# A fused attention and mixture-of-experts kernel: the attention stage put in another order, with the masks taken straight out of PSUM

## The chip, the cores and the metric

The kernel runs on one core of a Trainium2 chip. The metric is the device time of one execution in microseconds (us), as the median of three executions. A core has five engines that run side by side, each through its own list of instructions in order: TensorE (PE, matrix products; its weight loads are listed as PEld), VectorE (DVE), ScalarE (ACT), GpSimd (POOL) and SyncE (SP), which here only issues DMA transfers. They meet at semaphores: an instruction may wait until a semaphore has reached a count. Matrix products land in PSUM, which DVE and ACT read; all else lies in SBUF.

## What is computed

The reference has two layers on 16 batches of 256 tokens with 512 channels. The kernel's first stage does cross attention with 16 heads of 32 channels, with a squared ReLU in place of a softmax:

```python
scores = jnp.einsum('bqhd,bshd->bhqs', rq, rk) / sqrt(ADIM)
scores = jnp.where(mask[:, None, :, :], jnp.float32(-1e+32), scores)
t = jax.nn.relu(scores + nbias[0])
t = t * t
attn = t / (t.sum(-1, keepdims=True) + IEPS)
o = jnp.einsum('bhqs,bshd->bqhd', attn, rv).reshape(b, q, H * ADIM)
x = x + o @ Wo.T          # rq comes from the layer-normed x, rk and rv from the context
```

The second layer is a mixture of 16 experts (4 per token, chosen by a grouped gate) and a shared expert, on the layer-normed result. It is computed by two later stages that the change doesn't touch.

## The kernel before

All products of weights and activations are made of three float32r products: each operand is split into a high part (a cast, on ACT) and a low part (operand minus high part, on DVE or POOL), and `split_products` (L63) sums high times high, high times low and low times high.

`stage_attend` handles one batch per pass of a loop `body(i)`; the five engines each have a `body` of their own, and the order of its calls is written out by hand. In what follows, n = i + 1 is the next batch and j = i - 1 the last one. A batch has four chunks c of four heads.

- On PE: `scores(i, c)` (L344, 16 small products into PSUM banks 3 to 6, which all chunks share), `attend(i, c)` (L359, probabilities times values, and their sums), `o_unit(j, t)` (the output product of the batch before), `transposes(n, t)` (L295), `k_unit`, `q_unit`, `v_unit` (the projections of the next batch), `xn2t_unit`, `gate_unit` and `gate_sum` (the gate of the batch before).
- A chunk's way: `scores`, then ACT `relu` (L508: scale, bias, ReLU, out of PSUM into `probs`), DVE `apply_mask` (L699: minimum with `bound`, which is 0 where the mask shuts a key out and the largest float elsewhere), ACT `square` (L516), PE `attend`, DVE `divide` (L704, L706, L709), ACT `output_high` (L542), POOL `output_low` (L252). The next chunk's `scores` may overwrite the banks when `relu` has read them (semaphore `positive`). `o_unit(i, .)` waits for the last `output_low(i, 3)` (semaphore `o_low`).
- `make_bound(n)` on DVE (L685) makes `bound` from the byte mask `mask_t` of the next batch, once the DMA of that mask has landed (semaphore `mask_loaded`).
- Beside this, the weights of the 16 experts are split for the later stages, half an expert at a time, two halves per batch: load `expert_part`, ACT `expert_high` (L547), store, POOL `expert_low` (L247), store, load of the next half. Only one half is on the way at a time.
- POOL also makes the low part of the context, `context_low(n)` (L241), and the reciprocal standard deviations, `inverse_std` (L234, L237).
- SP issues every DMA of the stage in the order of its program, and each issue waits for its data: in `body(i)` the loads of x and context two batches ahead, the high and low store of the first half of expert i, the load of its second half, then `back_stores` (x1, the load of `x_res`, the normed rows, their transpose), then the next mask, then the second half's stores and the next load.

The last batch runs the same `body` with `more=False`, and with pieces of the shared expert in place of the next batch's work. After it come two stages: routing with the shared expert, and the experts.

## Time and profile before

| what | value |
|---|---|
| median of 3 executions | 1707.24 us (1706.79 to 1712.73) |
| the profiled execution's own time | 1712.07 us |
| its span on the core, first to last instruction | 1710.3 us |
| mean granted clock of TensorE | 0.987 of full speed |
| attention stage, from the first scores (39.00 us) to the last batch's output product (698.86 us) | 659.9 us |
| rest of the span | about 1050 us |

The profile lists for each engine the time in which it was busy, and for each instruction its start, its length and what it had waited for. A full clock of TensorE (1.00) is 2.4 GHz, a half clock (0.50) 1.2 GHz. One batch in the middle of the stage takes 40.3 us from its first scores to the next batch's first scores.

### The profile page before, as it was taken

What the parts mean: (1) busy time and instruction counts of PE and PEld (TensorE: products, weight loads), DVE (VectorE), ACT (ScalarE), POOL (GpSimd) and SP (SyncE); (2) the same over time, 40 slices, a digit from 0 to 9 for tenths busy, and PEclk for the clock granted to TensorE, in tenths of its full rate; (3) what the DMA queues carried; (4) which work ended last, traced back from release to release, by engine and by line L of the source; (5) the groups of instructions that cost most, each with busy time, mean ns of one, the idle gap of its engine ahead of it and who ended that gap; (6) DMA issues with size and microseconds to landing.
All of it is one profiled execution on the core that took longest, in us unless ns stands there. A gap on an engine that the chain in (4) does not pass through costs nothing.

```text
span 1710.3 us, 36217 instructions
## 1 busy us (share of the span) xinstructions
PE 1617.3 (95%) x11308; PEld 1314.5 (77%) x11309; DVE 1027.9 (60%) x1635; ACT 681.6 (40%) x1050; POOL 786.3 (46%) x752
## 2 busy tenths in 40 slices
PE   5899999999999996999999999999999999999996
PEld 5677777777777773889999977888878888878775
DVE  4677777777777777487767544444444444444443
ACT  3566666666666666311111122222222222222221
POOL 1344444444444433304861125755555555555553
PEclk9999999999999997999999999999999999999999
DMA  5365565555555554234222477977888777876664
GB/s 193 138 255 199 205 205 201 203 208 199 188 185 199 190 180 150 97 111 106 99 84 77 167 285 192 207 179 183 184 183 188 182 183 179 186 180 109 112 104 58
DMA packets 100269, 288.03 MB, mean 168 GB/s; under 512 B 14128, under 2 KB 16176, under 8 KB 99440
## 3 DMA queue, kind: packets, MB, share of 16 engines
q1 hardware_dynamic: 68176, 211.08, 35.0%
q0 software_dynamic: 32032, 76.16, 24.3%
q8 instruction: 35, 0.57, 0.1%
q14 instruction: 26, 0.21, 0.0%
HBM read 164.52 MB, written 122.68 MB: 168 GB/s over the span
## 4 chain that ended last, share of the span: by engine, by line
PE 65%; issue 11%; DVE 10%; POOL 7%; ACT 5%; DMA 2%; POOLq 0%; ACTq 0%; DVEq 0%; SPq 0%
PE banks L63 55%; PE banks L1410 3%; DVE probs L699 3%; POOL expert_part_low L247 3%; PE banks L359 2%; DMA out_rows<-result,row_of_place 2%; DVE rec L706 2%; POOL rstd L237 2%; PE banks L1433 2%; ACT probs L516 1%; ACT probs L508 1%; PE banks L344 1%; ACT expert_part_high L547 1%; POOL o_t L252 1%; POOL var_eps L234 1%
## 5 line engine op out<-in xcount | busy, mean ns | idle before, releaser
L63 PE MATMUL banks<-expert_weights,rows_t 128*128 x1716 | 464.8, 408 | 4.2 <-issue 2.0
L63 PEld LDWEIGHTS banks<-expert_weights,rows_t 128*128 128x128 f32 x1716 | 301.6, 188 | 61.4 <-issue 11.0
L1345 POOL DMA_INDIRECT out_rows<-result,row_of_place x143 | 227.8, 1593 | 181.9 <-DVE result L1538 130.4
L699 DVE TENSOR_TENSOR probs<-probs,bound 128x1024 f32<-128x1024 f32 x128 | 174.7, 1405 | 88.4 <-ACT probs L508 88.2
L63 PE MATMUL banks<-expert_weights,hidden_t 128*128 x858 | 221.7, 393 | 1.4 <-DVE hidden_t L1530 1.4
L1330 POOL DMA_INDIRECT rows<-xn_rows,token_of_place x143 | 150.7, 1054 | 130.5 <-DVE row_of_place L1290 57.0
L63 PE MATMUL banks<-shared_tokens_split,shared_w 128*128 128x256 f32 x1536 | 190.9, 285 | 1.6 <-DVE shared_tokens_split L921 1.6
L63 PEld LDWEIGHTS banks<-shared_tokens_split,shared_w 128*128 128x128 f32 x1536 | 188.1, 193 | 5.3 <-issue 2.2
L63 PEld LDWEIGHTS banks<-expert_weights,hidden_t 128*128 128x128 f32 x858 | 157.4, 188 | 42.7 <-issue 2.7
L1538 DVE TENSOR_SCALAR result<-banks,rows 128x512 f32<-128x512 f32 x143 | 107.4, 751 | 115.9 <-PE banks L63 111.7
L1486 ACT CAST rows_t<-banks 128x512 fp32r<-128x512 f32 x143 | 84.0, 587 | 197.2 <-PE banks L1410 196.9
L252 POOL TENSOR_TENSOR o_t<-o_all,o_t 128x256 fp32r<-128x256 f32 x64 | 47.7, 746 | 232.4 <-ACT o_t L542 232.4
L247 POOL TENSOR_TENSOR expert_part_low<-expert_part,expert_part_high 128x1536 fp32r<-128x1536 f32 x32 | 128.3, 4008 | 51.3 <-ACT expert_part_high L547 51.3
L1526 DVE TENSOR_TENSOR hidden<-banks,silu_g 128x256 f32<-128x256 f32 x143 | 60.7, 425 | 144.4 <-ACT silu_g L1496 144.4
L516 ACT ACTIVATE probs<-probs 128x1024 f32<-128x1024 f32 x128 | 132.5, 1065 | 28.7 <-DVE probs L699 26.4
L508 ACT ACTIVATE probs<-banks,nbias_all 128x1024 f32<-128x1024 f32 x128 | 135.8, 1113 | 14.2 <-PE banks L344 14.2
L1055 POOL TENSOR_SCALAR lane_hot<-lanes,lane_of 128x128 bf16<-128x128 f32 x128 | 93.1, 746 | 101.4 <-DVE block_of L1192 83.1
L1530 DVE TENSOR_TENSOR hidden_t<-banks,hidden_t 128x256 fp32r<-128x256 f32 x143 | 60.7, 425 | 105.7 <-ACT hidden_t L1491 105.7
L1491 ACT CAST hidden_t<-banks 128x256 fp32r<-128x256 f32 x143 | 53.4, 373 | 162.3 <-PE banks L1433 162.3
L1496 ACT ACTIVATE silu_g<-banks 128x256 f32<-128x256 f32 x143 | 55.0, 385 | 155.8 <-PE banks L63 155.8
L63 PE MATMUL banks<-ctx_t,wk 128*128 128x256 f32 x768 | 102.1, 290 | 14.0 <-DVE wk L748 11.2
L63 PEld LDWEIGHTS banks<-xn_t,wq 128*128 128x128 f32 x768 | 96.3, 196 | 23.6 <-issue 12.0
(187 smaller groups left out, 2439.3 us busy)
## 6 DMA issues: line engine op xcount, KB each, us to landing
expert_part<-in_w_experts SPq DMA_DIRECT2D x32, 768.0 KB, 6.5
weights_high<-expert_part_high SPq DMA_DIRECT2D x32, 768.0 KB, 3.3
weights_low<-expert_part_low SPq DMA_DIRECT2D x32, 768.0 KB, 4.0
expert_weights<-weights_high SPq DMA_DIRECT2D x16, 1536.0 KB, 9.8
expert_weights<-weights_low SPq DMA_DIRECT2D x16, 1536.0 KB, 14.0
ctx_in<-in_ctx_t SPq DMA_DIRECT2D x16, 512.0 KB, 4.0
x_in<-in_x SPq DMA_DIRECT2D x16, 512.0 KB, 6.1
x_res<-in_x SPq DMA_DIRECT2D x16, 512.0 KB, 7.7
```

The lines of the kernel that those rows point to most:

```text
L63: instruction = nc.tensor.matmul(out, left, right, start=(first and n == 0 and k == 0), stop=(last and n == len(pairs) - 1 and k == 2))
L247: nc.gpsimd.tensor_tensor(part_low[:], part[:], part_high[:].bitcast(F32), ALU.subtract).then_inc(part_low_ready, 1)
L252: nc.gpsimd.tensor_tensor(o_t[:, 1, c, :], o_all[:, c % 2, :], o_t[:, 0, c, :].bitcast(F32), ALU.subtract).then_inc(o_low, 1)
L508: nc.scalar.activation(probs[:, c % 2, heads, :, :].rearrange("p h t s -> p (h t s)"), sc[:, heads, :].rearrange("p h s -> p (h s)"), ACT. ...
L516: nc.scalar.activation(x, x, ACT.Square).then_inc(probs_ready, 1)
L699: nc.vector.tensor_tensor(x, x, allowed, ALU.min).then_inc(masked, 1)
L1055: nc.gpsimd.tensor_scalar(lane_hot[:, n % RING, :], lanes[:], lane_of[:, n // NT, n % NT:n % NT + 1], None, ALU.is_equal).then_inc(lane_ho ...
L1330: pool.indirect_dma_start(rows[:, b % TURNS, :], None, xn2_rows, bass.IndirectOffsetOnAxis(ap=plan["token"][:, b:b + 1], axis=0), bounds_c ...
L1345: pool.indirect_dma_start(T["out"], bass.IndirectOffsetOnAxis(ap=plan["row"][:, b:b + 1], axis=0), result[:, b % 4, :], None, bounds_check ...
L1486: nc.scalar.copy(rows_t[:, s, 0, :], rows_ps[s]).then_inc(rows_high, 1)
L1526: nc.vector.tensor_tensor(hidden[:, s, :], up_ps[:, s, F:2 * F], silu_g[:, s, :], ALU.mult).then_inc(hidden_ready, 1)
L1538: nc.vector.tensor_scalar(result[:, turn % 4, :], down_ps[:, turn % 2, :], rows[:, turn, bass.ds(D + expert, 1)], None, ALU.mult).then_inc ...
```

## The change

It does five things.

1. The ReLU step is gone. ACT scales the queries when it copies them out (`queries_out`); DVE's `apply_mask` reads the scores in PSUM itself and writes max(scores, -nbias) limited by `bound` (one SCALAR_TENSOR_TENSOR); ACT's `square` adds the bias. `bound` is now made by two instructions over all 512 columns, the second of which takes nbias off. `scores` waits for `masked` instead of `positive`.
2. The first chunk's scores and mask of a batch, `scores(n, 0)` and `apply_mask(n, 0)`, are done one place sooner: in the pass before, ahead of `attend(i, 3)` and `divide(i, 3)`. `make_bound(n)` comes ahead of them.
3. On POOL, each `expert_low` is put behind an `output_low`: the first half's behind `output_low(i, 0)`, the second half's behind `output_low(i, 2)`. ACT's `expert_high` of the second half follows `output_high(i, 2)`.
4. On PE and DVE some calls change places inside a batch (`xn2t_unit` ahead of `scores(i, 2)`, both `transposes` behind `o_unit`, and others).
5. The last batch has a `last_body` of its own on PE, ACT, DVE and POOL.

The order of SP's transfers isn't changed.

```diff
 # POOL
-        def body(i, back=True, next1=True, next2=True):
-            if next1:
-                context_low(i + 1)
-            expert_low(2 * i)
+        def body(i, back=True, next2=True):
+            context_low(i + 1)
             if back:
                 inverse_std(1, i - 1, var2, eps2, rstd2)
...
             output_low(i, 0)
-            output_low(i, 1)
+            expert_low(2 * i)
             if next2:
                 inverse_std(0, i + 2, var1, eps1, rstd1)
+            output_low(i, 1)
+            output_low(i, 2)
             expert_low(2 * i + 1)
-            output_low(i, 2)
-            output_low(i, 3)
+            output_low(i, 3)
+
+        def last_body(i):
+            shared.weight_low(pool, 0)
+            inverse_std(1, i - 1, var2, eps2, rstd2)
+            output_low(i, 0)
+            pool.wait_ge(xn2_ready, ST * i)
+            shared.weight_low(pool, 1)
+            output_low(i, 1)
+            expert_low(2 * i)
+            output_low(i, 2)
+            shared.weight_low(pool, 2)
+            output_low(i, 3)
+            expert_low(2 * i + 1)
 # PE
         def scores(i, c):
...
-            at_least(pe, positive, 8 * i + 2 * c)
+            at_least(pe, masked, 8 * i + 2 * c)
 # the end of PE's body
             attend(i, 2)
-            if more:
-                k_unit(n, 1)
...
+            k_unit(n, 1)
+            scores(n, 0)
             attend(i, 3)
-            if more:
-                v_unit(n, 0)
-                v_unit(n, 1)
+            v_unit(n, 0)
+            v_unit(n, 1)
+
+        def last_body(i):
+
+            j = i - 1
+            scores(i, 1)
+            o_unit(j, 0)
+            o_unit(j, 1)
+            attend(i, 0)
+            scores(i, 2)
+            attend(i, 1)
+            xn2t_unit(j, 0, False)
+            xn2t_unit(j, 1, False)
+            scores(i, 3)
+            gate_unit(j, False)
+            attend(i, 2)
+            gate_sum(j)
+            pe.wait_ge(masked, 8 * B)
+            shared.up(pe, 0, 0, 0)
+            attend(i, 3)
 # ACT
+            nc.scalar.activation(q_t[:, 2 * u:2 * u + 2, :], psum[:, (2, 0)[u], :].rearrange("p (c s) -> p c s", c=2), ACT.Copy,
+                                 scale=scale).then_inc(q_ready, 1)
-        def relu(i, c):
...
-                nc.scalar.activation(x, x, ACT.Square).then_inc(probs_ready, 1)
+                nc.scalar.activation(x, x, ACT.Square, bias=nbias[:, 0:1]).then_inc(probs_ready, 1)
 # DVE
-            for t in range(ST):
-                nc.vector.tensor_scalar(bound[:, t, :], mask[:, t, :], -big, big, ALU.mult, ALU.add).then_inc(bound_ready, 1)
+            nc.vector.tensor_scalar(bound[:], mask[:], 0.0, big, ALU.is_equal, ALU.mult).then_inc(bound_begun, 1)
+            at_least(dve, bound_begun, i + 1)
+            nc.vector.tensor_scalar(bound[:], bound[:], nbias[:, 0:1], None, ALU.subtract).then_inc(bound_ready, ST)
...
             at_least(dve, bound_ready, ST * (i + 1))
+            at_least(dve, av_ready, 4 * i + c - 1)
+            at_least(dve, scores_ready, 4 * i + c + 1)
...
-                nc.vector.tensor_tensor(x, x, allowed, ALU.min).then_inc(masked, 1)
+                heads = slice(2 * pair, 2 * pair + 2)
+                nc.vector.scalar_tensor_tensor(out=probs[:, c % 2, heads, :, :].rearrange("p h t s -> p h (t s)"),
+                                               in0=sc[:, heads, :], scalar=lowest[:, 0:1], in1=allowed,
+                                               op0=ALU.max, op1=ALU.min).then_inc(masked, 1)
 # the end of DVE's body
             divide(i, 2)
-            if more:
-                keys_out(n, 1)
-                make_bound(n)
-            else:
-                shared.hide(dve, 0, 0)
+            make_bound(n)
+            keys_out(n, 1)
+            apply_mask(n, 0)
+            divide(i, 3)
+
+        def last_body(i):
+            j = i - 1
+            apply_mask(i, 1)
+            shared.tokens_low(dve, 0)
+            residual(j)
+            divide(i, 0)
+            normalise2(j)
+            apply_mask(i, 2)
+            divide(i, 1)
+            apply_mask(i, 3)
+            divide(i, 2)
+            shared.hide(dve, 0, 0)
             divide(i, 3)
```

POOL in one pass before (that of batch 1, written out ahead of the loop and in the loop's order), from the context's low part (`ctx_t`) on; `o_t` rows are `output_low`:

```order
L241 TENSOR_TENSOR ctx_t<-ctx_in,ctx_t 128x1024 [waits ctx_high]
L247 TENSOR_TENSOR expert_part_low<-expert_part,expert_part_high 128x1536 [waits part_stored,part_high_ready]
L234 TENSOR_TENSOR var_eps<-mean_var,eps 128x2 [waits var2]
L237 TENSOR_TENSOR rstd<-var_eps,minus_half 128x2 [waits eps2]
L252 TENSOR_TENSOR o_t<-o_all,o_t 128x256 [waits o_high] x2
L234 TENSOR_TENSOR var_eps<-mean_var,eps 128x2 [waits var1]
L237 TENSOR_TENSOR rstd<-var_eps,minus_half 128x2 [waits eps1]
L247 TENSOR_TENSOR expert_part_low<-expert_part,expert_part_high 128x1536 [waits part_stored,part_high_ready]
L252 TENSOR_TENSOR o_t<-o_all,o_t 128x256 [waits o_high] x2
```

The same pass of POOL in the changed kernel:

```order
L242 TENSOR_TENSOR ctx_t<-ctx_in,ctx_t 128x1024 [waits ctx_high]
L235 TENSOR_TENSOR var_eps<-mean_var,eps 128x2 [waits var2]
L238 TENSOR_TENSOR rstd<-var_eps,minus_half 128x2 [waits eps2]
L253 TENSOR_TENSOR o_t<-o_all,o_t 128x256 [waits o_high]
L248 TENSOR_TENSOR expert_part_low<-expert_part,expert_part_high 128x1536 [waits part_stored,part_high_ready]
L235 TENSOR_TENSOR var_eps<-mean_var,eps 128x2 [waits var1]
L238 TENSOR_TENSOR rstd<-var_eps,minus_half 128x2 [waits eps1]
L253 TENSOR_TENSOR o_t<-o_all,o_t 128x256 [waits o_high] x2
L248 TENSOR_TENSOR expert_part_low<-expert_part,expert_part_high 128x1536 [waits part_stored,part_high_ready]
L253 TENSOR_TENSOR o_t<-o_all,o_t 128x256 [waits o_high]
```

The first expert half has moved from before the two reciprocals to behind the first chunk's output, and the second half one output later.

DVE at the end of a pass before, from the divide of chunk 2 to that of chunk 3 (`den`, `rec`, `o_all` are one divide, `k_t` is `keys_out`, `bound` is `make_bound`):

```order
L704 TENSOR_SCALAR den<-banks 128x256 [waits av_ready]
L706 RECIPROCAL rec<-den 128x256 [waits den_ready]
L709 TENSOR_TENSOR o_all<-banks,rec 128x256 [waits o_low,rec_ready]
L690 COPY k_t<-banks 128x512 [waits scores_ready,k_done]
L685 TENSOR_SCALAR bound<-mask_t 128x256 [waits masked,mask_loaded]
L685 TENSOR_SCALAR bound<-mask_t 128x256
L704 TENSOR_SCALAR den<-banks 128x256 [waits av_ready]
L706 RECIPROCAL rec<-den 128x256 [waits den_ready]
L709 TENSOR_TENSOR o_all<-banks,rec 128x256 [waits o_low,rec_ready]
```

The same place in the changed kernel, from the bound on:

```order
L693 TENSOR_SCALAR bound<-mask_t 128x512 [waits masked,mask_loaded]
L695 TENSOR_SCALAR bound<-bound,nbias_all 128x512 [waits bound_begun]
L700 COPY k_t<-banks 128x512 [waits scores_ready,k_done]
L711 SCALAR_TENSOR_TENSOR probs<-banks,lowest,bound 128x1024 [waits scores_ready,av_ready,bound_ready]
L711 SCALAR_TENSOR_TENSOR probs<-banks,lowest,bound 128x1024
L718 TENSOR_SCALAR den<-banks 128x256 [waits av_ready]
L720 RECIPROCAL rec<-den 128x256 [waits den_ready]
L723 TENSOR_TENSOR o_all<-banks,rec 128x256 [waits o_low,rec_ready]
```

The bound comes first, and the next batch's first mask stands between it and the last divide.

SP's transfers in one pass, the same in both kernels, from the first expert half's low store to the next mask:

```order
L155 DMA weights_low<-expert_part_low 128x1536 [waits part_low_ready]
L146 ISA [waits part_low_ready]
L146 DMA expert_part<-in_w_experts 128x1536
L159 ISA [waits x1_ready]
L159 DMA out_rows<-x_58 128x2x512
L146 ISA [waits x1_ready]
L146 DMA x_res<-in_x 128x2x512
L159 ISA [waits xn2_ready]
L159 DMA xn_rows<-xn_59 128x2x512
L159 DMA xn_columns<-xn_t 128x1024 [waits xn2t_ready]
L197 ISA
L197 DMA mask_t<-in_mask_t 128x512
```

Nothing has moved in this list; its first row waits for POOL's first `expert_low` of the pass.

## Rows read from the trace of the kernel before

**Rows 1.** Busy time by engine in five stretches (us from the span's start).
```profile
core 0: us, PE busy (x) PEld busy (x) DVE busy (x) ACT busy (x) POOL busy (x), PEclk, DMA share, GB/s
39.00:81.10 42.10, 32.81 (x321) 24.48 (x320) 27.49 (x35) 24.80 (x29) 14.88 (x9) 0.96 0.43 152
81.10:644.81 563.71, 536.75 (x5097) 414.21 (x5096) 423.35 (x581) 364.23 (x462) 239.84 (x152) 1.00 0.58 201
644.81:698.86 54.05, 37.61 (x333) 27.34 (x333) 37.78 (x33) 32.43 (x36) 26.15 (x11) 0.78 0.34 123
296.52:311.54 15.02, 14.11 (x168) 10.67 (x165) 12.46 (x20) 10.76 (x14) 2.69 (x5) 1.00 0.63 207
324.35:336.86 12.51, 12.51 (x108) 9.91 (x104) 9.61 (x13) 10.60 (x12) 8.46 (x4) 1.00 0.44 154
```

**Rows 2.** PE in the loop by time: start, length, engine, line, operation.
```profile
323.27 1.15 PE L344 MATMUL banks<-q_t,k_t 32*128 32x256 f32 x16
324.35 5.75 PE L63 MATMUL banks<-wo,o_t 128*128 128x512 f32 x24
```

**Rows 3.** DVE in the same batch by time.
```profile
310.76 2.35 DVE L699 TENSOR_TENSOR probs<-probs,bound 128x1024 f32<-128x1024 f32 x2
313.03 0.42 DVE L704 TENSOR_SCALAR den<-banks 128x256 f32<-128x256 f32 x1
...
315.27 0.42 DVE L709 TENSOR_TENSOR o_all<-banks,rec 128x256 f32<-128x256 f32 x1
315.61 0.68 DVE L690 COPY k_t<-banks 128x512 f32<-128x512 f32 x1
316.21 1.14 DVE L685 TENSOR_SCALAR bound<-mask_t 128x256 f32<-128x256 uint8 x2
```

**Rows 4.** POOL and ACT in the loop by time.
```profile
289.00 1.47 ACT L547 CAST expert_part_high<-expert_part 128x1536 fp32r<-128x1536 f32 x1
290.63 3.51 POOL L247 TENSOR_TENSOR expert_part_low<-expert_part,expert_part_high 128x1536 fp32r<-128x1536 f32 x1 [0.70 <-ACT expert_part_high L547]
308.07 0.74 POOL L252 TENSOR_TENSOR o_t<-o_all,o_t 128x256 fp32r<-128x256 f32 x1 [5.70 <-ACT o_t L542]
311.82 4.63 POOL L247 TENSOR_TENSOR expert_part_low<-expert_part,expert_part_high 128x1536 fp32r<-128x1536 f32 x1 [2.09 <-ACT expert_part_high L547]
```

**Rows 5.** SP's issues in the loop by time (start, length of the issue).
```profile
253.82 0.35 SPq L154 DMA_DIRECT2D weights_low<-expert_part_low  x1
...
258.28 0.37 SPq L158 DMA_DIRECT2D xn_rows<-xn  x1
```

**Rows 6.** DMA issues between 253 and 266 us: KB each, us from issue to landing.
```profile
weights_low<-expert_part_low SPq DMA_DIRECT2D x1, 768.0 KB, 4.5
...
xn_rows<-xn SPq DMA_DIRECT2D x1, 512.0 KB, 6.6
...
mask_t<-in_mask_t SPq DMA_DIRECT2D x1, 64.0 KB, 2.4
```

**Rows 7.** The smallest DMA of the start, issued at 3.46 us behind three large ones.
```profile
nbias_all<-in_nbias SPq DMA_DIRECT2D x1, 0.5 KB, 7.8
```

**Rows 8.** PE's busy time and granted clock in short stretches (busy, clock, DMA, GB/s).
```profile
51.45:56.00 4.55, 2.83 (x24) 1.00 0.96 336
68.90:71.90 3.00, 0.00 (x0) 1.00 0.42 170
71.90:75.30 3.40, 3.39 (x32) 0.50 0.62 199
677.70:686.20 8.50, 6.42 (x44) 0.61 0.48 173
```

**Rows 9.** The last batch and the first bound, by time.
```profile
38.76 0.49 DVE L685 TENSOR_SCALAR bound<-mask_t 128x256 f32<-128x256 uint8 x2
...
659.53 9.13 POOL L825 TENSOR_TENSOR shared_w<-shared_raw,shared_w 128x2048 fp32r<-128x2048 f32 x2
659.67 9.28 DVE L648 TENSOR_SCALAR xn<-x,mean_var,rstd 128x512 f32<-128x512 f32 x2 [0.66 <-POOL rstd L237]
```

**Rows 10.** A group of DVE by form (busy, mean ns, idle before).
```profile
L1283 DVE SCALAR_TENSOR_TENSOR token_high<-banks,token_of 128x144 f32<-128x144 f32 x1 | 0.3, 308 | 0.0
```

More of the change, by code:

```diff
@@ L412, in gate_sum, with body @@
             last.then_inc(gate_summed, 1)
-        def body(i, back=True, more=True):
+        def body(i, back=True):
             j, n = i - 1, i + 1
-            scores(i, 0)
+            scores(i, 1)
             if back:
@@ L420, in body @@
                 o_unit(j, 1)
-            if more:
-                transposes(n, 0)
-            scores(i, 1)
-            if more:
-                transposes(n, 1)
-                k_unit(n, 0)
+            transposes(n, 0)
+            transposes(n, 1)
+            k_unit(n, 0)
             attend(i, 0)
-            if more:
-                q_unit(n, 0)
+            q_unit(n, 0)
+            if back:
+                xn2t_unit(j, 0, True)
+                xn2t_unit(j, 1, True)
             scores(i, 2)
-            if back:
-                xn2t_unit(j, 0, more)
-                xn2t_unit(j, 1, more)
             attend(i, 1)
             if back:
-                gate_unit(j, more)
+                gate_unit(j, True)
             scores(i, 3)
-            if more:
-                q_unit(n, 1)
+            q_unit(n, 1)
             if back:
@@ L465, in _ @@
         pe.wait_ge(w_low, 4)
+        scores(0, 0)
         body(0, back=False)
@@ L469, in _ @@
             body(i)
-        body(B - 1, more=False)
+        last_body(B - 1)
         j = B - 1
@@ L577, in body @@
                 xn2t_out(j, 1)
+                gate_parts_out(j)
             square(i, 2)
             output_high(i, 1)
-            if back:
-                gate_parts_out(j)
-            relu(i, 3)
-            expert_high(2 * i + 1)
-            square(i, 3)
-            if more:
-                queries_out(n, 1)
-            else:
-                shared.weight_high(act, 2)
+            queries_out(n, 1)
             if back:
                 gate_out(j)
+            square(i, 3)
             output_high(i, 2)
-            if more:
-                v_out(n, 0)
-            else:
-                shared.silu(act, 0, 0)
+            expert_high(2 * i + 1)
+            v_out(n, 0)
             output_high(i, 3)
-            if more:
-                v_out(n, 1)
+            v_out(n, 1)
+        def last_body(i):
+            j = i - 1
+            act.wait_ge(k_done, 2 * B)
+            shared.weight_high(act, 0)
+            square(i, 0)
+            act.wait_ge(q_done, 2 * B)
+            act.wait_ge(v_done, ST * B)
+            shared.tokens_high(act, 0, 0)
+            square(i, 1)
+            shared.weight_high(act, 1)
+            expert_high(2 * i)
+            output_high(i, 0)
+            xn2t_out(j, 0)
+            xn2t_out(j, 1)
+            square(i, 2)
+            gate_parts_out(j)
+            output_high(i, 1)
+            gate_out(j)
+            square(i, 3)
+            output_high(i, 2)
+            shared.weight_high(act, 2)
+            shared.silu(act, 0, 0)
+            output_high(i, 3)
         staged = [probs[:, n, :, :, :].rearrange("p h t s -> p (h t s)").rearrange("p (c d) -> p c d", c=C)
@@ L624, in _ @@
         body(B - 2)
-        body(B - 1, more=False)
+        last_body(B - 1)
         shared.hidden_high(act, 0, 0)
+        expert_high(2 * B - 1)
         shared.tokens_high(act, 1, 1)
@@ L709, in divide, with body @@
             nc.vector.tensor_tensor(o_all[:, c % 2, :], av[:, 0, :], rec[:], ALU.mult).then_inc(o_ready, 1)
-        def body(i, back=True, more=True, more2=True):
+        def body(i, back=True, more2=True):
             j, n = i - 1, i + 1
-            apply_mask(i, 0)
+            apply_mask(i, 1)
             if back:
                 residual(j)
-            if more:
-                tokens_low(n, 0)
-            apply_mask(i, 1)
-            if more:
-                tokens_low(n, 1)
-                keys_out(n, 0)
+            tokens_low(n, 0)
+            tokens_low(n, 1)
             if back:
                 normalise2(j)
+            keys_out(n, 0)
             divide(i, 0)
@@ L726, in body @@
                 moments1(n + 1)
-            if not more:
-                shared.tokens_low(dve, 0)
             apply_mask(i, 2)
@@ L765, in _ @@
         normalise1(1)
+        dve.wait_ge(consts_loaded, 16 * 2)
+        nc.vector.tensor_scalar(lowest[:], nbias[:], -1.0, None, ALU.mult).then_inc(lowest_ready, 1)
+        dve.wait_ge(lowest_ready, 1)
+        dve.wait_ge(w_low, 4)
         make_bound(0)
+        apply_mask(0, 0)
         body(0, back=False)
```

67 lines of the change are left out of this document (17 added, 50 removed).

## The prediction

> **What bounds the kernel now.** I read the busy times by stretch first. The 14 batches from 81.10 to 644.81 us take 563.71 us, 40.27 each, of which PE is busy 536.75 us, 38.34 each [rows 1]: PE bounds the loop and waits 1.9 us per batch. That is all that a better order can win there, about 27 us in 14 batches. Batch 0 (39.00 to 81.10) has 42.10 us for 32.81 of PE work, and the last one, from its first scores to its own output product, 54.05 for 37.61 at a mean clock of 0.78 [rows 1]; there the order can win more per batch. The two later stages follow the last product in the same order as before, so a microsecond won or lost up to it is one won or lost at the end. The rest of the rows give the lengths of the steps, by which I follow one batch of the new order by hand.
>
> **The change, part by part.** Times in this part count from "o", the start of `o_unit(j, 0)`, the product that waits for the last `output_low` of the batch before.
>
> *ReLU gone.* ACT loses two instructions per chunk, which isn't what PE waits for. What frees the banks for the next scores is now DVE's pair of masks: scores 1.07 (323.27 to 324.35 [rows 2]), 0.14 until DVE starts, and 2.3 for the pair. The pair before takes 2.27 from its start to the next instruction [rows 3]. No row has a SCALAR_TENSOR_TENSOR of 1024 columns. The nearest with a PSUM input takes 308 ns for 144 columns [rows 10]; with one column per 1.04 ns (one cycle more than the 1.1 to 1.2 us of the old mask's 1024 allows) a big one takes 1.22 us. I take 2.3 for the pair, with 2.2 and 2.7 as ends. On PE, `attend(i, 1)` and `gate_unit` cover it but for some 0.15 us before `scores(i, 3)`. The new mask also no longer reads two SBUF operands while GpSimd works, which had made the first pair of a batch longer.
>
> *Scores one place sooner.* PE no longer waits for `divide(i, 2)` ahead of `attend(i, 3)`. With nothing else late, a batch would take 38.34 + 0.15 = 38.5 us.
>
> *GpSimd's splits moved; this is what decides.* The first `expert_low` now stands behind `output_low(i, 0)`:
> - o to the end of `attend(i, 0)`: 12.51 less one scores of 1.07, 11.44 [rows 1, 2].
> - `divide(i, 0)`: 0.14 to start, 2.66 from 313.03 to 315.69 [rows 3]: 14.24.
> - ACT's and GpSimd's output split: o_all ends at 307.55, POOL's ends at 308.81 [rows 4], 1.26: 15.5.
> - `expert_low`: 3.5 [rows 4]: 19.0. Before, it was done some 6 us after o (294.14, with o at 284.0).
>
> SP issues in order, and everything from the low store on waits for that: low store, the part's load, x1's store, x_res, the normed rows, their transpose, and last of all the next batch's mask. Before, the mask went out at 264.77 and landed in 2.4 us [rows 6], 9 us ahead of its use. Now x1, the rows and the transpose are long ready at 19.0, so all seven go out in a burst. Its length: the low store was issued at 253.82, and the normed rows, fifth in line, at 258.28 and landed 6.6 us later [rows 5, 6], 11.06 us after the low store began. The low store landed at 258.3, so the four behind it (2304 KB) took 6.6, or 1.47 per 512 KB; the transpose makes it 12.5, the mask 12.7. A small transfer doesn't overtake: 0.5 KB took 7.8 us behind large ones [rows 7]. In the old burst the queue held the high store too, for which I allow 0.4 less as the lower end. The mask lands at 31.0 to 31.7; I take 31.5.
>
> Meanwhile from the end of `attend(i, 0)` to that of `attend(i, 2)` PE has 14.11 us of work [rows 1], 14.25 with the 0.15: 25.7. `divide(i, 2)` ends at 28.5, and DVE then stands at `make_bound(n)` and waits for the mask. ACT's `output_high(i, 2)` and `expert_high` (0.45 and 1.47), and 0.16 to GpSimd [rows 4], start the second `expert_low` at 30.6. It runs until 34.1, and the mask lands inside it. Can DVE make the bound beside it? Two bounds of 256 columns took 0.49 us at the start of the kernel with GpSimd idle [rows 9], and 1.14 in the loop, where GpSimd's `expert_low` ended at 316.45 [rows 3, 4]: the first stood until then. In the last batch two normalising TENSOR_SCALARs took 9.28 us beside two splits of 9.13 [rows 9]. So the bound waits until 34.1. Then bound 0.9 (two of 512 columns), `keys_out` 0.6, mask pair 2.3, the divide of chunk 3 2.66, splits 1.3: the next o comes at 34.1 + 7.7 = **41.8**, against 40.27. In between PE stands 0.5 us at `scores(i+1, 1)`, whose mask ends at 37.9 while PE is done at 37.4, and 2.8 more, from 39.0 to 41.8, at the next o. `divide(i, 3)`, which used to follow `attend(i, 3)` straight away, is late behind the bound and the mask put ahead of it.
>
> The sum for the loop: batch 1 starts undisturbed and takes 39.0, a gain of 1.3; 13 batches lose 1.53, or 19.9.
>
> *The clock.* PE was idle for 3.0 us from 68.90, and the next 3.40 us ran at 0.50; from 677.70 to 686.20, 1.75 us idle and then work, the mean was 0.61; but 1.7 us idle from 51.45 left 1.00 [rows 8]. The new gap of 2.8 us, close behind another of 0.5, is on the wrong side of these in nearly every batch. A half clock of 3.40 us costs 1.7 of PE time, on the path since o follows; when the fall comes before the gap is over, part of it costs nothing. Bounds 0 and 1.7 per batch; nearest the row of 3.0 us, I take 1.4: 18.2 us in 13 batches.
>
> *Batch 0.* No stores of a batch before, so the mask is there. By the same lengths: second scores at 42.6 (as before, behind the first masks), k at 44.7, `attend(0, 0)` 47.7, q 49.6 (3.6 sooner than before, for tokens_low no longer stands behind a stretched mask), scores 52.6 and 56.4, q, attend, k, scores and attend to 68.4, v to 74.0, against 81.10: a gain of 7.1, between 4 and 9.
>
> *Last batch.* From `scores(15, 1)`, with o at 3.9: `attend(15, 0)` ends at 11.4; DVE first makes the shared tokens' low part, held up by the shared weights' split until 10.3, then the residual and its moments to 14.4 and the divide to 17.1; PE idles 4.6 us and then runs attend at half clock to 20.7, transposes to 22.8, scores 23.9, waits for ACT's squares until 25.4, attend and gate to 27.8, the shared expert's first half to 33.7 and its second, behind `attend(15, 3)`, to 41.3: o(15) at 41.3 instead of 54.05. A gain of 12.8, between 9 and 16. With o on time it would be 15.6. The gain is mainly that `normalise2` doesn't wait 9 us behind two weight splits.
>
> Sum: 19.9 - 1.3 + 18.2 - 7.1 - 12.8 = **+17 us**. It is made against the profiled execution (1712.07 us, span 1710.3), so a profile of the new kernel should show a span of about 1727; from the median of the runs, 1707.24, it gives **1724 us**.
>
> **The rivals.**
> 1. *The mask is there in time* (chance 0.10). If the burst took under 10 us, or the mask did not queue, both bounds would be done before GpSimd starts at 30.6. The loop is then PE's, 38.5 a batch: 14 x 1.77 = 24.8 gained, 7.1 and 15.6 beside: 1660 us, faster. Against it stand 11.06 us for five transfers alone; it decides at a landing of 29.7.
> 2. *The bound runs beside GpSimd's split* (0.08). Then it starts at 31.5, and o comes at 39.2: 13 x 1.1 and 1.8 in the loop, 7.1, 15: about 1669 us. Against it speak the stretched bounds and normalising steps [rows 3, 9].
> 3. *The forecast without the clock's loss* (0.20): 1706 us, no change. For it: the gap is borderline against 1.7 to 3.0 [rows 8].
> 4. *The new mask, too, is held up by GpSimd's split* (0.04), in `apply_mask(i, 2)`, which runs in the middle of the first `expert_low`: some 2.3 us per batch more, 1754. The old kernel's mask pair at 310.76 has two SBUF operands and is no witness for it. The Trainium skill (SBUF — State Buffer, "Who interferes with whom") says that a DVE instruction with at most one SBUF input, outside the two-port modes, does not contend with GpSimd. The new mask's tensors are one in PSUM and one in SBUF; no row shows such an instruction with a pointer scalar beside GpSimd. By that rule this rival falls away and the sum stays.
>
> The forecast itself has 0.58. Its own range: 1703 (half of the clock's loss gone, the ends of batch 0 and the last batch good) to 1734 (clock 1.7 per batch, 4 us, and mask pairs of 2.7, 4 us, and the ends bad).
>
> **How the numbers follow.** The range of eight in ten is 1694 to 1736: the forecast and rival 3, with a margin, and leaves out rivals 1, 2 and 4. Within 0.5% (8.5 us) a measurement of this kernel can't tell a change. Faster is rivals 1 and 2 and a little: 0.2. Same is rival 3 with the low end of the forecast, less rival 3's high end: 0.22. Slower: 0.58.
>
> **What the new profile would show.** SP's mask issue about 23 us after o and its landing 8 us later; DVE idle before `make_bound` until the DMA, and the first bound instruction over 2 us long, ending with GpSimd's second `expert_low`; PE idle 2.8 us ahead of `o_unit`, waiting for `output_low`; a loop batch of 41.8 to 43.5 us, with a mean granted clock under 1.00 in the loop; no wait ahead of `attend(i, 3)`; the last batch near 41 us. It is wrong if the loop batch is under 40 us, which means a mask or a bound on time, or if DVE's wait is there and PE's isn't, which means that I have the cover between `divide(i, 3)` and o too small.

## The result, and where the time went

The changed kernel takes 1740.05 us (median of 4, 1737.16 to 1748.75) against 1708.12 us of the kernel before: 1.0188 times as long, 95% interval 1.0156 to 1.0219. It is slower, as forecast, but the 1724 us were 16 us too few and the time lies above the range's end of 1736. The two profiled spans, 1738.2 and 1710.3 us, differ by 27.9. Another 4.8 us of the miss lie in where the forecast began: its sum was worked out against the profiled execution of before, 1712.07 us, and then added to the median of 1707.24. Beside the experiments below the kernel before was run again, with medians of 1709.8 to 1711.9 us, and each ratio there is against those of its own round.

Busy time by stretch of the changed kernel, which answers to [rows 1]: from the first scores to `scores(1, 1)`, batch 1, batches 2 to 14, and the last one up to `o_unit(15)`.

```profile
core 0: us, PE busy (x) PEld busy (x) DVE busy (x) ACT busy (x) POOL busy (x), PEclk, DMA share, GB/s
38.03:75.02 36.99, 33.29 (x338) 25.91 (x337) 29.25 (x39) 17.44 (x21) 13.59 (x9) 0.95 0.40 141
75.02:113.95 38.93, 38.06 (x365) 29.76 (x364) 28.10 (x40) 18.06 (x24) 13.52 (x10) 1.00 0.59 206
113.95:688.66 574.71, 527.63 (x4732) 409.66 (x4733) 405.34 (x540) 238.38 (x325) 183.51 (x141) 0.93 0.51 183
688.66:727.76 39.10, 33.22 (x317) 25.92 (x317) 27.55 (x33) 23.78 (x27) 22.58 (x12) 0.91 0.40 144
```

| term | forecast | measured | from |
|---|---|---|---|
| batch 0 | -7.1 | -6.1 | 81.10 against 75.02 |
| batch 1 | -1.3 | -1.3 | 40.27 against 38.93 |
| 13 batches, the wait | +19.9 | +19.0 | 13 x (41.73 - 40.27), 41.73 from the run with 11 idle products, below |
| 13 batches, the clock | +18.2 | +32.2 | 574.71 / 13 = 44.21, less 41.73, x 13 |
| last batch | -12.8 | -15.0 | 54.05 against 39.10 |
| the two later stages | 0 | -1.0 | 1010.4 against 1011.4 |
| sum | +17 | +27.9 | |

One batch of the loop by time follows. Its o, the start of `o_unit`, is at 293.25, and the next one at 337.59. First SP's issues, the low store at the head of the burst and the mask at its end:

```profile
314.98 0.36 SPq L155 DMA_DIRECT2D weights_low<-expert_part_low  x1
...
318.49 1.04 SPq L159 DMA_DIRECT2D xn_columns<-xn_t  x1
319.71 0.42 SPq L197 DMA_DIRECT2D mask_t<-in_mask_t  x1
```

Its landing, then DVE and GpSimd around it:

```profile
mask_t<-in_mask_t SPq DMA_DIRECT2D x1, 64.0 KB, 7.8
```

```profile
323.80 0.42 DVE L723 TENSOR_TENSOR o_all<-banks,rec 128x256 f32<-128x256 f32 x1
327.62 2.35 DVE L693 TENSOR_SCALAR bound<-mask_t 128x512 f32<-128x512 uint8 x1 [3.39 <-DMA mask_t<-in_mask_t]
330.07 0.49 DVE L695 TENSOR_SCALAR bound<-bound,nbias_all 128x512 f32<-128x512 f32 x1
```

```profile
311.48 3.47 POOL L248 TENSOR_TENSOR expert_part_low<-expert_part,expert_part_high 128x1536 fp32r<-128x1536 f32 x1
...
326.20 3.48 POOL L248 TENSOR_TENSOR expert_part_low<-expert_part,expert_part_high 128x1536 fp32r<-128x1536 f32 x1 [0.73 <-ACT expert_part_high L556]
```

And PE:

```profile
333.60 1.15 PE L352 MATMUL banks<-q_t,k_t 32*128 32x256 f32 x16 [0.46 <-DVE probs L711]
337.59 8.37 PE L63 MATMUL banks<-wo,o_t 128*128 128x512 f32 x24 [2.85 <-POOL o_t L253]
```

The mask was issued behind the transpose's store, 4.7 us after the low store, and landed 7.8 us after its issue, 12.5 us from the head of the burst. DVE stood 3.39 us for it, and then its first bound instruction, 0.42 us long when nothing is in the way, ended only with GpSimd's split (326.20 + 3.48 = 329.68, and the bound's 329.97). PE waits 0.46 at `scores(i+1, 1)` and 2.85 at `o_unit`. In the last row stands what was sized wrongly: `o_unit` itself takes 8.37 us instead of the 5.75 of [rows 2].

### The profile page after: what moved, and what is told of

It reads as the page before. It is cut to its first block, busy times and chain, and to the rows that moved or that the text cites. A ratio compares the mean times of both kernels' runs of the same rounds, so it can differ in the third digit from the quotient of the medians.

```text
span 1738.2 us, 36057 instructions
## 1 busy us (share of the span) xinstructions
PE 1640.0 (94%) x11308; PEld 1337.7 (77%) x11309; DVE 1029.9 (59%) x1636; ACT 559.3 (32%) x922; POOL 741.5 (43%) x752
## 4 chain that ended last, share of the span: by engine, by line
PE 79%; issue 9%; DVE 7%; ACT 2%; POOL 1%; DMA 1%; SPq 0%; POOLq 0%; DVEq 0%; ACTq 0%
PE banks L63 65%; PE banks L1436 4%; PE banks L367 3%; DVE probs L711 2%; PE banks L352 2%; PE banks L1459 2%; DVE rec L720 2%; ACT expert_part_high L556 1%; PE banks L1107 1%; PE banks L303 1%; PE banks L400 1%; POOL o_t L253 1%; POOL expert_part_low L248 0%; DMA mask_t<-in_mask_t 0%; DVE den L718 0%
## 5 line engine op out<-in xcount | busy, mean ns | idle before, releaser
L711 DVE SCALAR_TENSOR_TENSOR probs<-banks,lowest,bound 128x1024 f32<-128x1024 f32 x128 | 158.2, 1277 | 20.9 <-PE banks L352 17.9
L63 PE MATMUL banks<-wo,o_t 128*128 128x512 f32 x384 | 126.6, 502 | 39.7 <-POOL o_t L253 39.7
L63 PEld LDWEIGHTS banks<-wo,o_t 128*128 128x128 f32 x384 | 96.4, 256 | 69.1 <-ACT v_nat L530 42.3
L525 ACT ACTIVATE probs<-probs,nbias_all 128x1024 f32<-128x1024 f32 x128 | 139.0, 1145 | 4.7 <-DVE probs L711 4.5
L248 POOL TENSOR_TENSOR expert_part_low<-expert_part,expert_part_high 128x1536 fp32r<-128x1536 f32 x32 | 111.3, 3478 | 11.6 <-ACT expert_part_high L556 11.6
L720 DVE RECIPROCAL rec<-den 128x256 f32<-128x256 f32 x64 | 112.2, 1753 | 2.2
L63 PEld LDWEIGHTS banks<-ctx_t,wk 128*128 128x128 f32 x768 | 96.1, 195 | 21.7 <-issue 20.1
```

What stands on the lines that cost most here:

```text
L63: instruction = nc.tensor.matmul(out, left, right, start=(first and n == 0 and k == 0), stop=(last and n == len(pairs) - 1 and k == 2))
L248: nc.gpsimd.tensor_tensor(part_low[:], part[:], part_high[:].bitcast(F32), ALU.subtract).then_inc(part_low_ready, 1)
L525: nc.scalar.activation(x, x, ACT.Square, bias=nbias[:, 0:1]).then_inc(probs_ready, 1)
L711: nc.vector.scalar_tensor_tensor(out=probs[:, c % 2, heads, :, :].rearrange("p h t s -> p h (t s)"), in0=sc[:, heads, :], scalar=lowest[:, ...
L720: nc.vector.reciprocal(rec[:], den[:]).then_inc(rec_ready, 1)
```

## The experiments

### The mask fetched early, and GpSimd's split taken out of its way

The first run takes away the lateness and leaves the order as it is.

```diff
             at_least(sp, part_high_ready, nth + 1)
             sp.dma_start(pick(parts_high, e, h), part_high[:].bitcast(F32)).then_inc(part_stored, 16)
+            if mask_of is not None:
+                sp.dma_start(mask[:], pick(T["mask_t"], mask_of)).then_inc(mask_loaded, 16)
...
-            store_part(i, 0, 2 * i)
+            store_part(i, 0, 2 * i, i + 1)
...
-            if more:
-
-                sp.dma_start(mask[:], pick(T["mask_t"], i + 1)).then_inc(mask_loaded, 16)
```

> The changed kernel with one thing moved on SP: the next batch's mask is fetched right behind the high store of the first weight half instead of behind the four back stores and loads. Theory (the mask is late, and everything behind the bound is late with it): the mask lands some 15 us ahead of divide(i, 2), DVE has no wait at the bound, the bound is made before GpSimd starts its second split, PE doesn't stand at o_unit, the clock stays full. The distance from one o_unit to the next falls from 44.2 to about 38.5 us, 14 times 5.7 = 80 us less: about 1660 us (1652 to 1675). Rival (the order itself is too tight: bound, keys, a mask pair and a divide between divide(i, 2) and the next o_unit are too much whatever the mask does): DVE's wait goes, but o_unit still waits 2 us or more, batch 41 to 44 us, 1700 to 1735 us.

Measured: 1661.02 us (1659.46 to 1662.25), 0.9706 times the kernel before (0.9683 to 0.9730). DVE in a batch, the one wait that PE has in it, and the loop's 14 batches by busy time (columns as in the table of stretches above):

```profile
332.52 0.42 DVE L720 TENSOR_TENSOR o_all<-banks,rec 128x256 f32<-128x256 f32 x1
332.86 0.42 DVE L690 TENSOR_SCALAR bound<-mask_t 128x512 f32<-128x512 uint8 x1
```

```profile
323.77 1.15 PE L349 MATMUL banks<-q_t,k_t 32*128 32x256 f32 x16 [0.30 <-DVE probs L708]
```

```profile
74.57:611.05 536.48, 531.93 (x5100) 415.94 (x5096) 409.25 (x581) 256.83 (x351) 202.38 (x152) 1.00 0.59 211
```

That is 38.32 us per batch, with one wait of 0.30 us in it: the same order of work on the five engines, 79 us faster for the place of one 64 KB transfer. The rival, that the order is too tight in itself, is out.

The second run leaves the mask late and moves GpSimd's second split.

```diff
-            expert_low(2 * i + 1)
             output_low(i, 3)
+            expert_low(2 * i + 1)
```

> The changed kernel with GpSimd's second weight split of each batch moved behind output_low(i, 3), the mask as late as it is. Theory (the first bound instruction is held by GpSimd's split): the bound starts at the mask's landing and takes 0.45 instead of 2.35 us, the next o_unit comes 2 us sooner, PE's gap there is 0.8 instead of 2.85 us and the clock doesn't fall; 39.7 instead of 44.2 us per batch, about 1680 us (1670 to 1700), if the later split makes nothing else late. Rival (the bound's 2.35 us are its own, or the end of the same transfers, and not GpSimd's): the bound stays over 2 us, gap and clock as they are, 1735 to 1745 us.

Measured: 1691.38 us (1689.53 to 1699.27), ratio 0.9878 (0.9854 to 0.9903).

```profile
312.52 0.43 DVE L693 TENSOR_SCALAR bound<-mask_t 128x512 f32<-128x512 uint8 x1 [3.22 <-DMA mask_t<-in_mask_t]
```

```profile
320.56 1.64 PE L63 MATMUL banks<-wo,o_t 128*128 128x512 f32 x6 [1.28 <-POOL o_t L253]
```

DVE waits for the mask as long as before (3.22 us), and the bound takes 0.43 us: its 2.35 us were GpSimd's. Most batches take 39.6 to 39.9 us. The time is 11 us above the middle of what was expected. The profile is that of an execution of 1699.27 us, 8 us above the median; in it the second batch takes 45.2 us, since DVE waits 5.42 us for the load of x, which SP issues behind the split's store and 10 us later than in the changed kernel (122.50 against 112.73), and the last one takes 42.5 from `o_unit` to `o_unit` where the changed kernel takes 35.4. How much of this the median execution has is open.

The third run puts back GpSimd's first split, whose new place had been blamed for SP's lateness.

```diff
+            expert_low(2 * i)
             output_low(i, 0)
-            expert_low(2 * i)
```

> The changed kernel with GpSimd's first weight split back ahead of output_low(i, 0). The mask keeps its place behind the back stores. Theory (the place of this split is what makes SP's transfers late): the low store goes out some 6 us sooner, the mask's issue is then set by the transpose's store (ready about 19 us after o_unit) and the mask lands near 28 us after o_unit, before or just at divide(i, 2)'s end; no wait of over 1 us at the bound, batch 38.5 to 40 us, 1660 to 1685 us. The split may now stretch the two normalising instructions of DVE, which have some us of cover. Rival (the row of five transfers is the cause wherever it starts, or the split blocks DVE as much in its old place): batch over 41 us, over 1700 us.

Measured: 1679.24 us (1675.18 to 1684.92), ratio 0.9803 (0.9775 to 0.9830); DVE has no wait at the bound in any batch. The place of this one split makes the mask late. The old place has a price of its own, on DVE's two normalising instructions (`normalise2`), which take 1.00 us together elsewhere:

```profile
284.55 4.06 DVE L657 TENSOR_SCALAR xn<-x,mean_var,rstd 128x512 f32<-128x512 f32 x2
```

```profile
284.41 3.47 POOL L248 TENSOR_TENSOR expert_part_low<-expert_part,expert_part_high 128x1536 fp32r<-128x1536 f32 x1
```

The masks behind them come later, and PE waits 1.35 us ahead of `scores(i, 3)` where it waited 0.30 with the early mask:

```profile
295.82 1.15 PE L352 MATMUL banks<-q_t,k_t 32*128 32x256 f32 x16 [1.35 <-DVE probs L711]
```

In this profile, of an execution of 1684.92 us, a batch takes 39.6 us instead of 38.32. Over 14 batches that is the 18 us by which the run stays behind the early mask.

### What the gap costs in clock

PE's clock over the gap of the batch above and over the first one (from 115.10), in the changed kernel (columns: busy, clock, DMA share, GB/s):

```profile
334.75:337.59 2.84, 0.00 (x0) 0.79 0.60 234
337.59:343.00 5.41, 5.41 (x13) 0.50 0.25 87
...
115.10:117.95 2.85, 0.00 (x2) 1.00 1.03 431
117.95:121.30 3.35, 3.35 (x8) 0.50 1.03 430
```

The same gap is followed by 3.35 us of work at half clock in two batches (a loss of 1.6 us) and by some 5.4 us in the other twelve (2.6 us). Three runs fill the gap from its front with idle products, without moving the wait's end:

```diff
         def o_unit(j, t):
+            if t == 0 and not (isinstance(j, int) and j == B - 1):
+                at_least(pe, k_ready, 2 * (j + 2))
+                for _ in range(11):
+                    nc.tensor.matmul(psum[:, 1, :], wo[:, 0, 0, 0:P], wo[:, 0, 0, :], start=True, stop=True)
             at_least(pe, o_low, 4 * (j + 1))
```

> The changed kernel with 11 idle products (512 columns each, 0.24 us at full clock, 2.6 us together, into a free bank, their result not used) put on PE ahead of o_unit's wait, in batches 1 to 15. Nothing else changes, and the wait stays as long. Theory (the gap of 2.85 us costs the clock besides itself, and that is the part of the loss that was forecast too small, 1.4 against 2.4 us per batch): with the gap filled the clock stays 1.00, o_unit takes 5.75 instead of up to 8.4 us, the batch falls from 44.2 to 41.8 us: 30 us less, about 1710 us (1704 to 1716). Rival (the clock falls for another reason, or the lost time comes back as a longer wait): 1735 us or more.

Measured: 1710.41 us (1708.21 to 1712.62). PE over the 14 batches, clock 1.00, 41.73 us each:

```profile
80.08:664.33 584.25, 571.36 (x5251) 1.00 0.54 194
```

The wait ends no sooner after the work before it, and 30 us went: they were the clock's. They went although the idle products have a cost of their own ahead of the first `o_unit`, where there is no gap to fill: it starts 4 us later (80.08 against 76.09). With fewer products:

> The changed kernel with 4 idle products instead of 11 ahead of o_unit's wait (1 us, in front of the gap), so that PE stands 1.85 us there instead of 2.85. The wait ends when it did. Theory from the kernel before (idle stretches of 1.7 to 1.9 us that left the clock at 1.00): no fall in most batches, so the same 1710 us as with all 11 (1706 to 1718). Rival (the loss goes with the length of the gap): about 1720 us. Rival (what matters is that there is a gap, with another of 0.5 us close ahead): 1730 to 1740 us.

> The changed kernel with 2 idle products ahead of o_unit's wait, so that PE stands 2.3 us there (2.85 with none, 1.7 with four). What is still open is how the price of the clock goes with the length of the gap. Theory A (it is paid in full or not at all, batch by batch: the changed kernel paid 1.6 us in two batches and about 2.6 in the others, the one with four idle products paid in one batch of 14): each o_unit takes 5.75 or 7.3 us and more, with nothing between, and the number of falls lies between 1 and 14; 1722 to 1738 us. Theory B (the half clock lasts as long as the gap did): every batch pays some 80% of what it paid, each o_unit about 7.6 us, 1733 us. With falls in few batches, under 1722, the price of the gap sits between 2.3 and 2.85 us.

Measured: 1715.60 us (1711.04 to 1717.81) with four and 1715.99 us (1714.46 to 1719.43) with two. `o_unit` in the profile with two of them (four in a row, and the last before the last batch), and the one long one of the profile with four:

```profile
159.98 7.33 PE L63 MATMUL banks<-wo,o_t 128*128 128x512 f32 x24 [2.20 <-POOL o_t L253]
203.33 5.73 PE L63 MATMUL banks<-wo,o_t 128*128 128x512 f32 x24 [2.19 <-POOL o_t L253]
245.09 7.35 PE L63 MATMUL banks<-wo,o_t 128*128 128x512 f32 x24 [2.20 <-POOL o_t L253]
288.44 5.72 PE L63 MATMUL banks<-wo,o_t 128*128 128x512 f32 x24 [2.19 <-POOL o_t L253]
...
668.63 7.35 PE L63 MATMUL banks<-wo,o_t 128*128 128x512 f32 x24 [1.92 <-POOL o_t L253]
```

```profile
369.06 7.31 PE L63 MATMUL banks<-wo,o_t 128*128 128x512 f32 x24 [1.75 <-POOL o_t L253]
```

Batch by batch the fall comes or doesn't, with nothing between 5.7 and 7.3 us: in 1 of 13 `o_unit`s behind a gap of 1.72 to 1.75 us, in 5 of 13 behind 2.20, in all 14 behind 2.58 to 2.89, and only there does it cost 2.6 us. The last of the 14 gaps is shorter in each run: 1.45 us with four products, without a fall, and 1.92 us with two, with one. The profile with four products is that of an execution of 1711.04 us, 4.6 us under the median of ten. At 1.6 us a fall that median execution had about three falls more (an estimate from these numbers), so the chances behind 1.7 and 2.2 us lie closer together than the two profiles show. Theory B of the last run, a price by the gap's length, would have made each `o_unit` some 7.6 us long and is out. Theory A holds in kind, but even the lower end of its 1722 to 1738 us was too high: it had priced the falls at up to 2.6 us, and they cost 1.6. What makes the work at half clock last 3.35 or 5.4 us stays open.

### The ReLU's removal by itself

The first part of the change alone, on the kernel before (`lowest` holds -nbias):

```diff
-            at_least(pe, positive, 8 * i + 2 * c)
+            at_least(pe, masked, 8 * i + 2 * c)
...
-            relu(i, 3)
...
-                nc.vector.tensor_tensor(x, x, allowed, ALU.min).then_inc(masked, 1)
+                nc.vector.scalar_tensor_tensor(out=probs[:, c % 2, heads, :, :].rearrange("p h t s -> p h (t s)"),
+                                               in0=sc[:, heads, :], scalar=lowest[:, 0:1], in1=allowed,
+                                               op0=ALU.max, op1=ALU.min).then_inc(masked, 1)
```

> The kernel before with the first part of the change alone: no ReLU on ACT, the masks straight out of PSUM, the bias in the square, bound made by two instructions, scores waiting for masked. All places stay as before, and so do GpSimd's splits and the mask's load. Theory (this part is harmless, and the loss came from the moved split): the mask pair takes the 2.47 us that the changed kernel showed, the divide of chunk 2 comes sooner since the mask doesn't wait for a ReLU, so the wait of 1.09 us ahead of attend(i, 3) shrinks; 39.0 to 40.0 us per batch against 40.3, about 1695 us (1685 to 1705). Rival (scores waiting for DVE instead of ACT costs as much as it saves, or DVE becomes the bound): 1705 us or more.

Measured: 1757.73 us (1754.02 to 1759.68), 1.0267 times the kernel before (1.0245 to 1.0288). This expectation, of about 1695 us, was wrong by 63 us. The time lies on the rival's side of 1705 us, but for a reason that neither side had named. DVE, ACT, GpSimd and PE in one batch of it:

```profile
325.17 0.42 DVE L701 TENSOR_TENSOR o_all<-banks,rec 128x256 f32<-128x256 f32 x1
327.87 4.18 DVE L635 TENSOR_SCALAR xn<-x_in,mean_var,rstd 128x512 f32<-128x512 f32 x2 [2.28 <-POOL rstd L238]
331.98 2.46 DVE L689 SCALAR_TENSOR_TENSOR probs<-banks,lowest,bound 128x1024 f32<-128x1024 f32 x2
```

```profile
326.20 1.48 ACT L538 CAST expert_part_high<-expert_part 128x1536 fp32r<-128x1536 f32 x1
```

```profile
327.83 3.49 POOL L248 TENSOR_TENSOR expert_part_low<-expert_part,expert_part_high 128x1536 fp32r<-128x1536 f32 x1
```

```profile
337.08 1.24 PE L360 MATMUL banks<-probs,v_nat 128*32 128x256 f32 x16 [4.38 <-DVE o_all L701]
```

`normalise1` waits for the reciprocal, which GpSimd makes behind `output_low(i, 1)`, and the second split follows it at once. In the kernel before, GpSimd stood 2.09 us ahead of that split, until ACT had made the high part [rows 4], and in that gap `normalise1` ran:

```profile
309.84 1.00 DVE L648 TENSOR_SCALAR xn<-x_in,mean_var,rstd 128x512 f32<-128x512 f32 x2 [2.29 <-POOL rstd L237]
```

Without its ReLUs ACT has the high part ready at 327.68, before the reciprocal is made (327.77). The gap is closed, and the split takes `normalise1` with it; the last mask, `divide(i, 2)` and `attend(i, 3)` follow, and the clock falls too. To test that, one call is moved on top of it:

```diff
-            output_low(i, 1)
             if next2:
                 inverse_std(0, i + 2, var1, eps1, rstd1)
+            output_low(i, 1)
```

> The kernel with the ReLU gone and all else as before (which took 1758 us), with one call moved on GpSimd: inverse_std(0, i + 2) ahead of output_low(i, 1) instead of behind it; both weight splits stay where they were in the kernel before. Theory (without the ReLU, normalise1 of DVE had waited for this reciprocal and then ran beside GpSimd's second split, 4.18 us instead of 1.0, and PE stood 4.4 us at attend(i, 3) for it): normalise1 is done before the split starts, the wait at attend(i, 3) is gone, PE is all that bounds the loop, 38.3 to 38.8 us per batch; with the last batch as it was there (48 us from one o_unit to the next) about 1676 us (1668 to 1690). Rival (the order of before is too tight without the ReLU in other places too): a batch of over 40 us, over 1700 us.

Measured: 1667.75 us (1665.33 to 1669.99), ratio 0.9741 (0.9723 to 0.9760): 90 us less for one call, and just under the range of 1668 to 1690. The 14 batches:

```profile
74.50:607.07 532.57, 532.57 (x5101) 415.59 (x5097) 411.75 (x581) 266.77 (x351) 198.89 (x152) 1.00 0.60 213
```

PE is busy in every microsecond of them, 38.04 us per batch. So part one and the sooner reciprocal together are worth 31 us in the loop; no run moves the reciprocal alone on the kernel before, so their shares aren't known. The rest of the new order adds nothing to that: the order of before, with the scores where they were, is 0.28 us per batch faster than the new one with its mask on time. What the scores one place sooner do by themselves no run shows.

### The last batch

On the kernel with the early mask, the splits of the last batch are put where they were before:

```diff
         def last_body(i):
-            shared.weight_low(pool, 0)
             inverse_std(1, i - 1, var2, eps2, rstd2)
+            shared.weight_low(pool, 0)
+            shared.weight_low(pool, 1)
             output_low(i, 0)
-            pool.wait_ge(xn2_ready, ST * i)
-            shared.weight_low(pool, 1)
```

> The changed kernel with the early mask, and in the last batch alone GpSimd's first two weight splits of the shared expert back to back behind the reciprocal standard deviation, as in the kernel before, instead of one ahead of it and one behind output_low(15, 0). Theory (the last batch gained because normalise2 no longer runs beside these splits): normalise2's two instructions take 7 to 9 us instead of 1.0, the next mask pair and all behind it come 7 us later, the clock falls once more: 7 to 10 us above the 1661 us of the early mask, 1668 to 1672. Rival (GpSimd's splits don't hold DVE, only the order of waits in the last batch mattered): within 2 us of 1661.

Measured: 1666.52 us (1664.70 to 1669.87) against 1661.02.

```profile
621.86 7.99 DVE L653 TENSOR_SCALAR xn<-x,mean_var,rstd 128x512 f32<-128x512 f32 x2
```

```profile
620.39 9.17 POOL L847 TENSOR_TENSOR shared_w<-shared_raw,shared_w 128x2048 fp32r<-128x2048 f32 x2
```

The mechanism is the one expected, the price 5.5 us instead of 7 to 10: with the first split out of its way the shared tokens' low part, and with it `divide(15, 0)` and `attend(15, 1)`, come 1.5 us sooner. Set beside the last batch's gain of 15.0 us it is about a third; to what in its order the rest belongs no run shows.

Last, the loop of 38.04 us per batch, with the ReLU gone and the reciprocal sooner, and a last batch in the new manner together:

> The kernel with the ReLU gone and inverse_std(0, i + 2) one place sooner (the loop that ran 38.04 us per batch), with a last batch written out in the manner of the change: one shared weight split ahead of the reciprocal and one behind output_low(15, 0), xn2t_unit and the gate later on PE, the residual ahead of the second mask, the shared tokens' low part behind divide(15, 1). Theory (the last batch's gain doesn't depend on the loop's order): from o_unit(14) to o_unit(15) 36 to 39 us instead of 49.2, so about 1657 us (1652 to 1663), a little under the 1661 of the changed kernel with the early mask, since the loop is 0.26 us per batch faster and the last batch about the same. Rival (with scores(15, 0) not done ahead, the last batch waits at attend and scores for the masks what it gains at the splits): 1663 to 1670 us.

Measured: 1656.74 us (1655.24 to 1662.40), ratio 0.9689 (0.9671 to 0.9708), the lowest median of all. The last batch, `o_unit` to `o_unit`, takes 37.57 us instead of 49.19:

```profile
607.11:644.68 37.57, 33.12 (x320) 24.99 (x317) 27.11 (x32) 22.94 (x25) 21.65 (x11) 0.91 0.34 120
```

## Why the prediction came out as it did

- *The split behind `output_low(i, 0)` makes the mask late, GpSimd's second split holds the bound, and o comes at 41.8 us*: right. The changed kernel shows 12.5 us from the low store to the mask, the bound ending with the split, 2.85 us of idle PE ahead of `o_unit`, and with the clock held up a batch of 41.73 us. Each half was shown by itself: the early mask removes DVE's wait and PE's at `o_unit`, the later split only the stretch of the bound. The new mask pair took 2.48 us against the 2.3 of the sum. One reading on the way was wrong and changed nothing: the old first split was done 10.1 us after o (294.14 against 284.01), not "some 6". The Trainium skill (SBUF — State Buffer, "Who interferes with whom") says that a `tensor_scalar` in a two-port mode and a GpSimd instruction shut each other out for the whole instruction; the traces agree, in three places: the bound (2.35 instead of 0.43 us), `normalise1` (4.18 instead of 1.0) and `normalise2` (7.99).
- *Batch 0, batch 1, last batch*: -7.1, -1.3 and -12.8 us forecast, -6.1, -1.3 and -15.0 measured; the first and the last had bounds and lie inside them. That the last batch gains "mainly" because `normalise2` no longer stands behind the weight splits isn't borne out: putting the splits back cost 5.5 of the 15 us.
- *Rival 1* is the run with the early mask: 1661 us, forecast 1660. *Rival 2*, the bound free of GpSimd, has the run with the later split as its nearest, 1691 us against 1669; there the mask is as late as before, and the later split delays the load of x in one batch and the last batch. *Rival 3*, no loss of clock, is the run with 11 idle products: 1710 us, 4 of them the cost of the products ahead of the first `o_unit`; forecast 1706.
- *Rival 4*, the new mask held up by GpSimd's split too, is out. In the run with the early mask the pair in the middle of a split takes what it takes elsewhere, 2.48 us, and all 128 masks of the changed kernel take 1.271 to 1.286 us each. This agrees with the Trainium skill (SBUF — State Buffer, "Who interferes with whom"), by which a DVE instruction with at most one SBUF input, outside the two-port modes, doesn't contend with GpSimd:

```profile
321.24 2.48 DVE L708 SCALAR_TENSOR_TENSOR probs<-banks,lowest,bound 128x1024 f32<-128x1024 f32 x2 [0.79 <-PE banks L349]
```

```profile
320.18 3.47 POOL L245 TENSOR_TENSOR expert_part_low<-expert_part,expert_part_high 128x1536 fp32r<-128x1536 f32 x1
```

- *The clock, 1.4 us per batch with 1.7 as its upper bound: this is the step that failed.* It measured 2.48 us, 14 us more in 13 batches. With the 4.8 us of the profiled execution on top, and less the 3 us that the other terms gave back, that is the miss of 16. The bound was taken from one stretch of 3.40 us at half clock in [rows 8]. The other row there, 8.50 us at a mean of 0.61, had been quoted only for where the fall begins; 8.50 x 0.39 / 0.5 is 6.6 us at half clock, 3.3 us of cost, and the changed kernel's stretch is about that long: 1.2 us of it in the gap and 5.4 in `o_unit`. With the longer row, and the part of it that lies in the gap taken off in the proportion of the forecast (1.4 of 1.7), the term would have been 2.7 us per batch and the sum near +34 us, which 27.9 lies under. That it is all on the path was said rightly: the step times after o are those of the forecast plus 2.3 to 2.8 us each. So the mask went out 26.5 us after o instead of "about 23", and the batch took 44.2 us, above the 41.8 to 43.5 that the prediction gave as a sign. The last batch took 39.1 us instead of some 41; the other signs were there.
- *"ACT loses two instructions per chunk, which isn't what PE waits for"* was true of this change as a whole and hid what they did: they kept GpSimd's second split behind `normalise1`. Change 3 moves `inverse_std` ahead of `output_low(i, 1)` besides moving the splits; that part of it mends what part 1 breaks, and the split's new place makes the mask late.

## What to carry to other kernels

Where a queue issues in order, a moved producer moves everything behind it: look at the last and smallest transfer of the burst, as it is the cheapest to put elsewhere. An instruction that is removed may have been the delay that kept two others apart; before a removal is costed at nothing, list what its engine does next and what that sets free. And when a stall is costed, let every stretch at half clock behind a gap of that size set the price and its upper bound, not the nearest alone.

## What the runs showed of the hardware

- A gap of 2.58 to 2.89 us in PE's work ahead of `o_unit` cost the clock in 14 of 14 cases, one of 2.20 in 5 of 13, one of 1.72 to 1.75 in 1 of 13 (and, by the run's median, in more than that in other executions), at 1.6 or 2.6 us each. In the run with the later split 11 such gaps of 1.23 to 1.50 us and one of 1.99 cost nothing. Idle products that left 0.15 us of gap took the whole loss away.
- SCALAR_TENSOR_TENSOR of 128 x 1024 from PSUM and a mask in SBUF: 1.27 to 1.29 us, 2.48 for a pair, the same beside a split of GpSimd and without one. The old TENSOR_TENSOR with both operands in SBUF had a mean of 1.41 us, and in the pair at 292.58 us, beside the split of 290.63 [rows 4], one took 2.64.
